# A fused GNN kernel: the first unit led by the left projections, and the last additions and a normalisation on GpSimd

**Profile.** One profiled execution on the slowest core, in us unless ns is written; L12 is line 12 of the kernel. 1 busy time (PEld: TensorE's weight loads), 2 busy tenths in 40 slices (PEclk: granted clock), 3 DMA queues, 4 the chain that ended last, 5 costly groups with the idle time before them and its releaser, 6 DMA issues.

```text
span 825.5 us, 13444 instructions
## 1 busy us (share of the span) xinstructions
PE 811.7 (98%) x4481; PEld 739.7 (90%) x4481; DVE 685.9 (83%) x1376; ACT 496.3 (60%) x899; POOL 408.0 (49%) x403
## 2 busy tenths in 40 slices
PE   9999999999999999999999999999999999999994
PEld 8998899998899998999988999988999989999883
DVE  6786688879888788897879888798887888978886
ACT  5665554757557475564756647575574755637567
POOL 2443464445646445474455645456464454744534
PEclk9999999999999999999999999999999999999997
DMA  8540403303242150422403233142421505123012
GB/s 231 144 104 9 81 14 77 103 21 83 78 90 90 28 129 24 91 90 49 130 11 80 90 76 104 23 83 76 91 90 29 128 23 128 40 48 119 1 39 76
DMA packets 127667, 62.35 MB, mean 76 GB/s; under 512 B 100592, under 2 KB 127344, under 8 KB 127600
## 3 DMA queue, kind: packets, MB, share of 16 engines
q1 hardware_dynamic: 127456, 61.31, 29.1%
q10 hardware_dynamic: 144, 0.20, 0.1%
HBM read 37.88 MB, written 12.58 MB: 61 GB/s over the span
## 4 chain that ended last, share of the span: by engine, by line
PE 98%; DMA 1%; ACT 0%; issue 0%; POOL 0%; POOLq 0%; SPq 0%; DVE 0%
PE ps_n L447 16%; PE ps_n L446 16%; PE ps_n L445 16%; PE ps_v L445 9%; PE ps_v L447 9%; PE ps_v L446 9%; PE ps_u L447 7%; PE ps_u L445 7%; PE ps_u L446 7%; PE ps_c L445 1%; PE ps_c L447 1%; PE ps_c L446 1%; DMA c_sb<-in_L_gnn_W_lin_dram 1%; PE ps_v L487 0%; ACT h_full L746 0%
## 5 line engine op out<-in xcount | busy, mean ns | idle before, releaser
L1473 POOL TENSOR_TENSOR v_lo<-vb,v_hi 128x384 fp32r<-128x384 f32 x127 | 132.3, 1042 | 154.4 <-ACT v_hi L716 154.4
L730 ACT ACTIVATE n_hi<-ps_n 128x512 fp32r<-128x512 f32 x192 | 114.3, 596 | 119.8 <-PE ps_n L447 119.7
L1050 DVE TENSOR_TENSOR n_lo<-ps_n,n_hi 128x512 fp32r<-128x512 f32 x192 | 131.0, 684 | 53.6 <-ACT n_hi L730 52.7
L445 PE MATMUL ps_v<-wlinT_hi,hT_hi 128*128 128x384 f32 x378 | 127.0, 336 | 0.0
L447 PE MATMUL ps_v<-wlinT_hi,hT_lo 128*128 128x384 f32 x378 | 126.8, 335 | 0.0
L446 PE MATMUL ps_v<-wlinT_lo,hT_hi 128*128 128x384 f32 x378 | 126.6, 335 | 0.0
L1486 POOL TENSOR_TENSOR std<-mv,half 128x4 f32<-128x4 f32 x31 | 38.2, 1231 | 163.2 <-DVE mv L1077 163.2
L447 PE MATMUL ps_n<-hT_hi,wL_lo 128*128 128x512 f32 x288 | 112.9, 392 | 0.0
L716 ACT ACTIVATE v_hi<-vb 128x384 fp32r<-128x384 f32 x128 | 66.6, 520 | 77.0 <-DVE vb L1037 76.7
L446 PE MATMUL ps_n<-hT_lo,wL_hi 128*128 128x512 f32 x288 | 112.6, 391 | 0.0
L447 PE MATMUL ps_n<-hT_hi,wR_lo 128*128 128x512 f32 x288 | 112.4, 390 | 0.0
(11 more groups left out here) (171 smaller groups left out, 1889.9 us busy)
## 6 DMA issues: line engine op xcount, KB each, us to landing
x_in<-in_x_dram SPq DMA_DIRECT2D x60, 192.0 KB, 4.0
out_dram<-y_out SPq DMA_DIRECT2D x15, 768.0 KB, 5.6
x_res<-in_x_dram SPq DMA_DIRECT2D x14, 768.0 KB, 5.1
h_full<-c_sb SPq DMA_DIRECT2D x224, 48.0 KB, 2.0
adjT<-in_adj_dram SPq DMA_DIRECT2D x64, 64.0 KB, 3.6
adj_in<-in_adj_dram SPq DMA_DIRECT2D x16, 256.0 KB, 2.9
x_in<-in_x_dram SPq DMA_DIRECT2D x2, 768.0 KB, 4.9
c_sb<-in_L_gnn_W_left_dram SPq DMA_DIRECT2D x2, 576.0 KB, 6.4
```

The lines of the kernel that those rows point to most:

```text
L445: nc.tensor.matmul(dst, s_hi, m_hi, start=first, stop=False)
L730: nc.scalar.activation(n_hi[:, ch, :, side, :], ps_n[o % 3][:, :].rearrange("p (q i) -> p q i", q=G), ACT.Copy).then_inc(act_nhi, 1)
L1050: nc.vector.tensor_tensor(n_lo[:, ch, :, side, :], ps_n[o % 3][:, :].rearrange("p (q i) -> p q i", q=G), n_hi[:, ch, :, side, :].bitcast(F32),
L1473: nc.gpsimd.tensor_tensor(v_lo[n % 2][:, q, 0:H], vb[:, q % 2, :], v_hi[n % 2][:, q, 0:H].bitcast(F32), ALU.subtract)\
```

**Starting point.**

| what | us |
|---|---|
| median of 3 runs | 827.66 (827.45 to 828.59) |
| profiled execution, its own time | 827.34 |
| its span | 825.5 |
| TensorE busy (weight loads apart) | 811.7 |
| VectorE busy | 685.9 |
| ScalarE busy | 496.3 |
| GpSimd busy | 408.0 |
| TensorE busy in 0 to 5 us | 3.88 |
| TensorE busy in 5 to 8 us | 2.48 |
| TensorE busy in 8 to 60 us | 52.0 |
| TensorE busy in 812 to 818 us | 1.46 |

**Computes.**

```python
h = hidden_state                      # x: (64, 128, 384), adj: (64, 128, 128)
for l in range(2):
    m_left = einsum('bsh,oh->bso', h, W_left[l])
    m_right = einsum('bsh,oh->bso', h, W_right[l])
    u_left = einsum('bih,bjh->bij', h, m_left) / sqrt(384)
    u_right = einsum('bih,bjh->bij', h, m_right) / sqrt(384)
    u = u_left * triu(adj) + u_right * swapaxes(triu(adj, k=1), 1, 2)
    e = exp(u) * adj
    attention = e / (sum(e, axis=2) + 1e-10)
    ctx = attention @ (einsum('bsh,oh->bso', h, W_lin[l]) + b_lin[l])
    h = relu((ctx - mean) / (std + 1e-3) * ln_a[l] + ln_b[l])
out = layernorm(x + h)
```

**Patch.** In the first unit the three left projections come first, over two samples at a time, each third of W_left loaded and split by itself; the right projections and the values follow. W_lin of layer 0 is loaded in blocks and transposed by VectorE rather than TensorE. The second layer's left and right weights are loaded from ScalarE's queue once the first layer's splits are done. Some matmuls that kept TensorE going are dropped. At the end GpSimd adds `ln_b` for two of the last four samples rather than one, and makes one normalisation of the group before; the last two contexts take their low value part last.

```diff
-        x_bank = [ps_n[2], ps_c, ps_n[1]]
-        wlin_bank = ps_u + [ps_n[0]]
...
+        def part_of(k, o):
+            return divmod(o, 2) if k else (o % KC, o // KC)
+        def right_split(d):
+            return KC + 1 + d if d < 2 else 3 * KC
...
-            return 2 * (g + 1) + (g >= NG - 2) + (g >= NG - 1)
+            return 2 * (g + 1) + (g >= NG - 2)
...
+            def load_first_right():
+                sp.dma_start(y_out[:, 0:KC, :], w_right[0].rearrange("(p c) h -> p c h", p=P)).then_inc(d_w[2], 16)
+            def load_first_left(c):
+                sp.dma_start(c_sb[1][:, c, 0:H], w_left[0].rearrange("(p c) h -> p c h", p=P)[:, c, :])\
+                    .then_inc(d_wleft[c], 16)
...
             load_first_x(0)
-            load_w(0)
+            for c in range(KC):
+                load_first_left(c)
             load_first_x(1)
-            load_w(1)
+            load_first_right()
+            load_wlin_blocks(0)
             load_bias(0)
-            load_w(2)
             load_x(1)
             load_adj_blocks(0)
             load_adj(0)
-            load_wlin_blocks()
+            sp.wait_ge(dve_wlo, 9)
+            load_wlin_blocks(1)
...
-            sp.wait_ge(dve_wlo, 8)
-            load_w(4)
-            sp.wait_ge(dve_wlo, 9)
-            load_w(5)
...
+                    sp.wait_ge(act_out, applied(g))
+                    if g == NG - 2:
+                        sp.wait_ge(pool_out, 1)
...
+                def first_left():
                     for c in range(KC):
-                        if c == 1:
+                        if c == 2:
                             for b in range(KC):
                                 x_transposes(b, 1)
                         pe.wait_ge(dve_tlo, c + 1)
                         pe.wait_ge(act_whi, c + 1)
-                        for q in range(2):
+                        for d in range(KC):
                             for part in (hT_hi, hT_lo):
-                                nc.tensor.matmul(ps_v[q][:, 0:H], part[0][:, c, q, :], wlin_hi[0][:, c, :],
+                                nc.tensor.matmul(ps_n[d][:, 0:256], w_hi[0][0][:, c, d * P:(d + 1) * P],
+                                                 part[0][:, c, 0:2, :],
                                                  start=c == 0 and part is hT_hi, stop=False)
                         pe.wait_ge(dve_wlo, c + 1)
-                        for q in range(2):
-                            last = nc.tensor.matmul(ps_v[q][:, 0:H], hT_hi[0][:, c, q, :], wlin_lo[0][:, c, :],
-                                                    start=False, stop=c == KC - 1)
-                            if c == KC - 1:
-                                last.then_inc(pe_v, 1)
+                        for d in range(KC):
+                            nc.tensor.matmul(ps_n[d][:, 0:256], w_lo[0][0][:, c, d * P:(d + 1) * P],
+                                             hT_hi[0][:, c, 0:2, :], start=False, stop=c == KC - 1)
+                    for d in range(KC):
+                        for c in range(KC):
+                            if d == 0:
+                                pe.wait_ge(dve_tlo, KC + c + 1)
+                            last = product3(ps_n[d][:, 256:512],
+                                            (w_hi[0][0][:, c, d * P:(d + 1) * P], w_lo[0][0][:, c, d * P:(d + 1) * P],
+                                             hT_hi[0][:, c, 2:4, :], hT_lo[0][:, c, 2:4, :]),
+                                            c == 0, c == KC - 1)
+                        last.then_inc(pe_n, 1)
...
+                def last_context(q):
+                    pe.wait_ge(dve_elo, 1)
+                    pe.wait_ge(act_vhi, 4 * (k - 1) + q + 1)
+                    dst = c_bank(q, k)[:, 0:HV]
+                    nc.tensor.matmul(dst, e_hi[:, q, :], v_hi[pb][:, q, :], start=True, stop=False)
+                    nc.tensor.matmul(dst, e_lo[:, q, :], v_hi[pb][:, q, :], start=False, stop=False)
+                    if q == 2:
+                        pe.wait_ge(pool_vlo, 4 * (k - 1) + 3)
+                    else:
+                        pe.wait_ge(dve_vlo, 1)
+                    nc.tensor.matmul(dst, e_hi[:, q, :], v_lo[pb][:, q, :], start=False, stop=True).then_inc(pe_c, 1)
...
-                    nc.tensor.matmul(ps_v[0][:, 0:P], um[:, 0, 0, 0, :], um[:, 0, 0, 0, :], start=True, stop=True)
-                    wlin_transposes()
-                    for _ in range(2):
-                        nc.tensor.matmul(ps_v[0][:, 0:P], ident[:, :], ident[:, :], start=True, stop=True)
...
-                    first_values()
-                    projection(0)
+                    first_left()
+                    projection(3)
+                    projection(4)
+                    values(0)
+                    values(1)
+                    projection(5)
                     values(2)
...
+            def load_second_w():
+                act.wait_ge(dve_wlo, 3 * KC)
+                nc.scalar.dma_start(c_sb[1][:, 0:KC, 0:H], w_left[1].rearrange("(p c) h -> p c h", p=P))\
+                    .then_inc(d_w[4], 16)
+                nc.scalar.dma_start(y_out[:, 0:KC, :], w_right[1].rearrange("(p c) h -> p c h", p=P))\
+                    .then_inc(d_w[5], 16)
...
-                    for c in range(KC):
-                        x_high(c, 0)
-                    for c in range(KC):
-                        wlin_hi_part(c)
+                    x_high(0, 0)
+                    first_left_high(0)
+                    x_high(1, 0)
+                    x_high(2, 0)
+                    first_left_high(1)
+                    first_left_high(2)
                     return
                 if k == 0:
-                    first_w_high(0, 0)
                     for c in range(KC):
                         x_high(c, 1)
+                    first_right_high(0)
+                    n_high(0)
+                    first_right_high(1)
+                    n_high(1)
+                    wlin_hi_part(0)
+                    n_high(2)
+                    wlin_hi_part(1)
+                    n_high(3)
+                    wlin_hi_part(2)
+                    first_right_high(2)
+                    n_high(4)
+                    load_second_w()
                     v_high(0)
-                    first_w_high(0, 1)
+                    h_next(0)
                     v_high(1)
-                    first_w_high(1, 0)
-                    first_w_high(1, 1)
-                    n_high(0)
-                    first_w_high(2, 0)
-                    first_w_high(2, 1)
+                    h_next(1)
+                    n_high(5)
+                    h_next(2)
+                    w_hi_parts(1, [c_sb[1][:, 0:KC, 0:H], y_out[:, 0:KC, :]])
+                    v_high(2)
+                    v_high(3)
+                    return
...
                     last_gain(2)
+                    last_gain(3)
                     final_apply(2, NG - 2)
-                    final_apply(3, NG - 2)
...
-                    for c in range(KC):
-                        x_low(c, 0)
-                    for c in range(KC):
-                        wlin_lo_part(c)
+                    x_low(0, 0)
+                    first_left_low(0)
+                    x_low(1, 0)
+                    x_low(2, 0)
+                    first_left_low(1)
+                    first_left_low(2)
...
-                        if q != 2:
+                        if q < 2:
                             affine(q, normed)
                         residual(q, normed)
+                    sum_stats(3, normed)
                     first_scalars(normed)
-                    sum_stats(3, normed)
                     final_scalars(normed)
...
+                    first_right_low(0)
+                    wlin_turn(0, 0)
+                    n_low(0)
+                    first_right_low(1)
+                    n_low(1)
+                    wlin_turn(0, 1)
+                    n_low(2)
+                    wlin_lo_part(0)
+                    wlin_turn(0, 2)
+                    wlin_lo_part(1)
+                    n_low(3)
+                    wlin_lo_part(2)
+                    first_right_low(2)
+                    n_low(4)
                     dve.wait_ge(d_bias[0], 16)
-                if before:
-                    masked(0)
+                    v_bias(0)
+                    x_turn(1, 0)
+                    v_bias(1)
+                    x_turn(1, 1)
+                    x_turn(1, 2)
+                    n_low(5)
+                    h_split(0)
+                    adj_turn()
+                    h_split(1)
+                    v_bias(2)
+                    h_split(2)
+                    v_bias(3)
+                    for c in range(KC):
+                        wlin_turn(1, c)
...
+                def final_apply(q, g):
+                    pool.wait_ge(dve_fshift, finals(g, 0))
+                    nc.gpsimd.tensor_scalar(out_buf(g)[:, q, :], summed(g)[:, q, 0:H], rstd[:, q:q + 1],
```

(170 more changed lines are left out.)

19 lines of the change are left out of this document (4 added, 15 removed).

**Forecast.** The prediction took TensorE, busy 812 of 825.5 us, as the bound, leaving only the two ends and new waits. Start -0.3 and end -0.1 us gave -0.4 together: 827.3 us, range 826.3 to 828.4.

**After the run.** About level: a run takes 0.24% more time than it did.

| | before | after |
|---|---|---|
| median, us | 828.09 (827.45 to 829.97, 8 runs) | 830.15 (828.5 to 832.06, 8 runs) |
| ratio to before | | 1.0024 (1.0015 to 1.0033) |
| span of the profiled execution | 825.5 | 828.3 |
| TensorE busy | 811.7 | 812.2 |

The kernel became slower by about 2 us. The 827.34 us of the profiled execution before is the lowest of all its times, so the two spans (2.8 us apart) overstate the difference of the medians. TensorE's work is the same, so the loss must be idle time or a later start.

A forecast was written before the change was run, and what follows sets the result against it.

The forecast's parts named there:

- the second layer's weights come later: Unit 0: weights split until about 32 us, two v tiles behind; TensorE needs the buffers at about 34, so no wait.
- The rival on the slow side: Late weight load delays v tiles, TensorE starves in unit 1, VectorE late in unit 0: 3 us lost, 830.3; slower 0.09.
- An earlier start: Kernel start: without nine transposes and fillers, about 1.5 us dropped, first left projection at about 5.8 us.
- 0.4 us for splits that come one after another: Start: ScalarE's splits feed the first left projection one after the other, costing some 0.4 us.
- 0.3 us for left projections in halves: Start: left projections in two halves of 256 columns cost an estimated 0.3 us more in all.
- 0.5 us of new waits from VectorE's extra transposes: Start: three more VectorE transposes, 0.7 us each, among its splits make TensorE wait an estimated 0.5 us.
- The start as a whole: Sum for the kernel's start: -1.5 + 0.4 + 0.3 + 0.5 = -0.3 us.
- The end: From about 816 us: ScalarE loses a normalisation, GpSimd finishes at about 819.2, before the variance at 819.75; -0.1 us.

**Why the prediction was wrong.**

The prediction had 827.3 us (826.3 to 828.4) and no change; measured were 830.15 us, 0.24% above before. Its forecast was 0.4 us less than 827.66, the median then known of the kernel before; in more runs that kernel measured 828.09 and, over 35 runs, 827.98. The main cause of the loss is one that the prediction never priced: the change moves the three means of the second layer's W_lin on ScalarE from the end of unit 0 into unit 1, ahead of the split of the fourth n tile. Moved alone in the kernel before they made it 829.39 us against 827.98 (ratio 1.0015, 1.0006 to 1.0023); put back alone in the changed kernel they gave 828.14 (1.0000, 0.9991 to 1.0008). In the three traces with the means in unit 1 that unit is 27.65 us long, in the three without them 26.46, and the head of unit 2 adds 0.32 to 0.36: some 1.54 us in all.

- **The step that failed: the second layer's weights come later, and "I expect no wait, narrowly".** The prediction followed the later weights to two v tiles of ScalarE and put the rest of that engine's order at nothing. The weights and these tiles were in time: their splits ran at 26.47 and 28.79 us, the two v tiles behind them at 30.52, and TensorE never waited for a v buffer. The wait came at 57.00 us, where the prediction had looked at about 34, from other work of the same engine for the same layer. ScalarE makes three means at 0.7 us each; its fourth n tile came at 51.88 us, 4.69 us after the third instead of 2.59. VectorE idled 2.71 us for it, and by the fixed order of its program it then still had 2.06 us of W_lin low parts and a transpose before the last two low parts of n, which hold up TensorE's last scores. So slack of an engine that is 60% busy was no slack at that place. The Trainium skill, "PSUM — Partial Sum Buffer", Engine vs sequencer instructions, says that "ScalarE/VectorE/GpSimdE queues are strict FIFO"; the trace agrees, with a low part of n ready to be made from 12.46 us and made at 14.56, behind a transpose.
- **The rival on the slow side, 830.3 us.** It named v tiles delayed by the late weights, and VectorE late in unit 0, for 3 us together. That 830.15 came so near is luck: the v tiles held up nothing, the loss in unit 1 went by the n tile and is about half of that sum, and VectorE's lateness in unit 0, which was there, shows no cost in the times.
- **An earlier start, dropping about 1.5 us.** Nearly right in these two profiles: the first left projection stands at 6.05 us (forecast: about 5.8) where the first value matmul stood at 7.30, 1.25 us earlier. In the other profile of the old start TensorE ran its first transposes more slowly and that matmul stood at 7.99; in the four of the new start the projection stands at 6.05 to 6.19. So it is 1.1 to 1.9 us.
- **0.4 us for splits that come one after another, 0.3 us for left projections in halves.** The second was right: 27 matmuls of 256 columns took 3.24 us and 27 of 512 took 6.12, so 54 of the first cost 0.36 us more than 27 of the second. The first shows in the changed kernel's profile as no wait at all, in one other as 0.49 us.
- **0.5 us of new waits from VectorE's extra transposes.** The place was right, the size and the reason were not: 1.70 us in one wait, and not for the 0.7 us that a transpose takes (0.69 measured) but because the transpose waited until 13.95 us for W_lin's load. That load is issued from 3.71 us on, behind x, W_left and W_right, where it was issued at 1.29 before, and in rows of 384 bytes while the DMA engines were fully taken (202 GB/s in 8 to 11 us, against 284 before); no run separates the two. Putting the transpose later took the 1.70 us away and brought 0.7 us of waits for W_lin's low parts. With the means left in unit 1 the kernel so measured 829.32 us against 830.15, with overlapping intervals, and with the means back 828.22 against 828.14.
- **A term that it lacked at the start.** The second half of the first x is now issued at 2.72 us instead of 1.80, behind three loads of W_left, and TensorE waited up to 1.28 us for it (1.28, 0.36, 0.21 and 0 in four profiles; 0 in both with the old order).
- **The start as a whole, -0.3 us.** In the two profiles it is +1.13, and the parts add up to about that: -1.25 for the earlier start, +1.70 for the wait, +0.36 for the halves, and some +0.3 as the first nine matmuls took 1.36 us instead of 1.08. In the times this doesn't appear: with the means back alone, the whole rest of the change measured 1.0000 (0.9991 to 1.0008). The forecast lies within that, and so does a loss of half a microsecond.
- **The end, -0.1 us.** From the last unit's first context matmul to the last variance 9.10 us became 9.08. GpSimd's normalisation took 1.38 us, more than the 1.00 allowed for, but it was done at 821.96 us, before the variance at 822.39. What the prediction left out is the store behind that normalisation: it is issued 2.1 us later against the rest of the end (8.72 us after that matmul instead of 6.60), close to the last stores. From the variance to the end of the span it took 5.75 and 5.70 us in the two profiles with the old end, and 5.91, 6.29, 5.91 and 5.81 in the four with the new one, where the slowest store took 3.8 to 3.9 us to land instead of 3.5. So the end probably loses 0.1 to 0.5 us rather than gaining 0.1 (an estimate from these six profiles; no run changes the end alone).

What stays open: the two profiles differ by 2.67 us at unit 3, of which the means are 1.54. The rest, 1.13 us, lies at the start, and the start itself varies: unit 1 began at 31.20 us in the kernel before and at 31.73 in the one that shares its start. The medians don't tell the start's own cost from zero. In them the means are worth 1.41 us moved alone and 2.01 us put back, so they make most of the 2.06 us lost, and whether all of it isn't shown.

**What to carry to other kernels.**

When a diff moves work of a side engine to make room at one place, price it at the place where it lands: which tile stands behind it in that engine's program, what the next engine still has to do once it comes, and who waits there. In a kernel whose main engine is 98% busy, work in a queue can hold up more than its own time: a transpose of 0.69 us that waited for a load, ahead of a low part that was ready, made TensorE wait 1.70 us. And when a wait is taken away, look for where it turns up next before counting it as won: with the means back, taking that one away gave 828.22 us against 828.14.

**What the runs showed of the hardware.**

GpSimd made the scale-and-shift of a 128x384 tile with two per-partition scalars in 1.38 us, where ScalarE takes about 0.65 (two in 1.29 before); adding two 128x384 tensors took it 0.9 to 1.0 us (the profile's spans on GpSimd are rough). The second half of the first x kept TensorE waiting 0 to 1.28 us in four profiles with the same program in front of it, and TensorE's first pairs of 128x128 transposes took 0.39 to 0.40 us in one profile and 0.63 to 0.67 in another of the same start, at a granted clock that reads 1.00 in both. So single profiles of kernels whose difference lies in the first 10 us can't be compared to better than about a microsecond. Later lengths repeat far better: unit 1 was 26.46 us long in three profiles and 27.65 in the three others.
